# One of the twelve corners of a tap group scaled by GpSimd, six by ScalarE

**Profile.** The page is one execution under the profiler, slowest core; times in us unless marked ns, Lnnn a source line. Parts: engine busy times, 40 slices in busy tenths (PEclk is TensorE's granted clock), DMA queues, the critical chain, the costliest instruction groups (busy, mean ns, idle before and its releaser), DMA issues.

```text
span 656.2 us, 11071 instructions
## 1 busy us (share of the span) xinstructions
PE 514.9 (78%) x3723; PEld 450.2 (69%) x3723; DVE 534.7 (81%) x1609; ACT 373.1 (57%) x1018; POOL 414.7 (63%) x433
## 2 busy tenths in 40 slices
PE   5973776756667888988897999699676989999425
PEld 4663766656665777878786988588565878889324
DVE  5889999767778877997887998688657998888897
ACT  5665676646658666877665887576411322242047
POOL 3047577788777787777777777873057777750042
PEclk9996899879799999989997999989887789999859
DMA  8766566655766668767669667564021193110002
GB/s 260 222 190 201 149 198 202 203 175 175 210 187 203 192 156 247 209 187 204 183 180 241 188 180 209 164 203 104 1 54 31 33 12 68 31 8 1 1 17 112
DMA packets 58197, 94.97 MB, mean 145 GB/s; under 512 B 21916, under 2 KB 36892, under 8 KB 58140
## 3 DMA queue, kind: packets, MB, share of 16 engines
q0 software_dynamic: 25600, 76.50, 41.1%
q1 hardware_dynamic: 32540, 17.75, 12.1%
HBM read 87.49 MB, written 6.71 MB: 144 GB/s over the span
## 4 chain that ended last, share of the span: by engine, by line
POOL 39%; PE 20%; DVE 20%; issue 13%; DMA 4%; ACT 3%; SPq 0%; DVEq 0%; ACTq 0%
POOL arena L483 39%; PE bank L753 7%; DVE x_tok L1604 3%; PE bank L598 3%; DMA arena<-cells,idx_i 2%; PE bank L665 2%; PE bank L742 2%; PE bank L578 2%; PE bank L654 2%; DVE arena L1285 1%; DVE scratch L1286 1%; DVE arena L1311 1%; DVE padded L1313 1%; PE bank L609 1%; DVE arena L1220 1%
## 5 line engine op out<-in xcount | busy, mean ns | idle before, releaser
L483 POOL DMA_INDIRECT arena<-cells,idx_i x288 | 318.4, 1106 | 125.0 <-issue 85.0
L881 ACT ACTIVATE arena<-arena,corner_w 128x128 f32<-128x128 f32 x672 | 206.7, 390 | 99.9 <-DMA arena<-cells,idx_i 99.7
L598 PE MATMUL bank<-ident,arena 128*128 128x128 f32 x1152 | 154.5, 287 | 75.8 <-ACT arena L881 53.8
L598 PEld LDWEIGHTS bank<-ident,arena 128*128 128x128 f32 x1152 | 136.2, 148 | 105.7 <-ACT arena L881 72.6
L1110 DVE TENSOR_TENSOR arena<-arena,corner_w 128x640 f32<-128x640 f32 x96 | 79.2, 825 | 58.8 <-DMA arena<-cells,idx_i 57.8
L501 POOL DMA_INDIRECT padded<-src_rows,pk_src x80 | 79.5, 994 | 28.0 <-issue 23.8
L895 ACT ACTIVATE scratch<-bank,b_sb 128x512 f32<-128x512 f32 x64 | 43.8, 686 | 79.6 <-PE bank L654 79.6
L609 PE MATMUL bank<-dcnw_sb,scratch 128*128 128x128 f32 x576 | 84.4, 285 | 0.0
L609 PEld LDWEIGHTS bank<-dcnw_sb,scratch 128*128 128x128 f32 x576 | 76.4, 202 | 0.0
L665 PE MATMUL bank<-w_sb,scratch 128*128 128x128 f32 x512 | 67.9, 289 | 9.1 <-DVE arena L1152 4.9
L665 PEld LDWEIGHTS bank<-w_sb,scratch 128*128 128x128 f32 x512 | 64.6, 203 | 12.1 <-issue 8.9
(11 more groups left out here) (258 smaller groups left out, 646.2 us busy)
## 6 DMA issues: line engine op xcount, KB each, us to landing
arena<-cells,idx_i POOLq DMA_INDIRECT x288, 3.7
scratch<-in_L_ffn_edge_index_dram SPq DMA_DIRECT2D x32, 128.0 KB, 3.4
padded<-lo_rows SPq DMA_DIRECT2D x8, 320.0 KB, 3.5
chan<-in_x_dram SPq DMA_DIRECT2D x4, 512.0 KB, 4.7
cells<-n_tok SPq DMA_DIRECT2D x4, 512.0 KB, 3.7
out_dram<-chan SPq DMA_DIRECT2D x8, 256.0 KB, 2.0
cells<-n_tok SPq DMA_DIRECT2D x4, 448.0 KB, 4.6
padded<-src_rows,pk_src POOLq DMA_INDIRECT x80, 2.5
```

The lines of the kernel that those rows point to most:

```text
L483: nc.gpsimd.indirect_dma_start(cell[:, u, k, :, :].rearrange("p c f -> p (c f)"), None, squares[t // TB], bass.IndirectOffsetOnAxis(ap=idx ...
L598: mm = nc.tensor.matmul(banks[m % 2][:, j * P:(j + 1) * P], cell[:, t % 2, 3 * g + j, c, :], ident[:, :], is_transpose=True, start=(c == 0 ...
L881: ins = nc.scalar.activation(cell[:, u, k, c, :], cell[:, u, k, c, :], ACT.Copy, scale=corner_w[:, t, k, c:c + 1])
```

**Starting point.**

- time, median of 3 runs: 660.59 us (658.39 to 661.44)
- time of the profiled execution: 657.9 us
- its span: 656.2 us
- busy share of the span: PE, DVE, POOL, ACT: 78%, 81%, 63%, 57%
- chain that ended last: POOL, PE, DVE, "issue": 39%, 20%, 20%, 13%
- first and last gather of corners (L483) start: 39.0 us, 448.9 us

**Reference program.**

```
x = x + dcnv2(ln_c(x))          # change lies here
t = tokens(x);  t = t + experts(ln_t(t), edges)

def dcnv2(x):
    py, px = base + offsets(x)                    # 9 taps for each position
    sampled = g00 * (1 - wy) * (1 - wx) + g01 * (1 - wy) * wx \
            + g10 * wy * (1 - wx) + g11 * wy * wx # g: gathered rows of 128 channels
    return einsum(sampled * mask, dcn_w)
```

**Patch.** GpSimd multiplies corner 0 of each group by its weight, in place. It does this for group m - 2 behind the three gathers of group m, and for the last two groups behind the last gathers. ScalarE starts at corner 1 (six instructions instead of seven). VectorE's five corners are as before. The transposes of a group wait for one more semaphore.

```diff
+        scaled_p = sem("scaled_p")
...
+            def corner(m):
+                t, g = divmod(m, 3)
+                pool.wait_ge(cells_in[3 * (t % 2) + g], 48 * (t // 2 + 1))
+                nc.gpsimd.tensor_scalar(cell[:, t % 2, 3 * g, 0, :], cell[:, t % 2, 3 * g, 0, :],
+                                        corner_w[:, t, 3 * g, 0:1], None, ALU.mult).then_inc(scaled_p, 1)
...
                             .then_inc(cells_in[3 * u + g], 16)
+                    if 3 * t + g >= 2:
+                        corner(3 * t + g - 2)
+            corner(3 * NT - 2)
+            corner(3 * NT - 1)
...
             def turn(m):
                 t, g = divmod(m, 3)
+                pe.wait_ge(scaled_p, m + 1)
                 pe.wait_ge(scaled_a, m + 1)
                 pe.wait_ge(scaled_v, m + 1)
...
                 ac.wait_ge(cells_in[3 * u + g], 48 * (t // 2 + 1))
-                for n in range(BY_ACT):
+                for n in range(1, BY_ACT):
```

**Predicted.** GpSimd was taken to bound the kernel from first to last gather; 96 added scalings cost 63 to 71 us, or 92 to 100 us with gaps. Taking 76 us, it predicted 737 us, between 716 and 765 us.

**Effect.** New time over old: 1.0884, so slower.

The changed kernel takes 719.22 us (median of 10 runs, 716.06 to 722.22), the kernel before 660.76 us (10 runs, 655.39 to 665.19). The ratio is 1.0884, with a 95% interval of 1.0845 to 1.0923: slower by 58.5 us. The profiled executions have spans of 656.2 and 713.4 us, 57.2 us apart.

A forecast was written before the change was run, and what follows sets the result against it.

The forecast's parts named there:

- GpSimd bounds the stretch, so ScalarE's relief brings next to nothing: First to last gather: GpSimd is never idle beyond gaps and 7.5 us of waits; relieving ScalarE of 37 us returns almost nothing.
- A scaling takes 0.66 to 0.74 us, 63 to 71 us in all: Between GpSimd's gathers: 96 added multiplications lie on the path, at 0.66 to 0.74 us each, 63 to 71 us.
- A gap of 0.3 us may come with each: At GpSimd's added scalings: each may also take a gather-like gap of 0.3 us, making 92 to 100 us.
- A scaling may be slow beside a busy VectorE: At GpSimd's added scalings: they could also slow beside a busy VectorE; no size was given.
- The 7.5 us of waits for transposes may vanish: Between GpSimd's gathers: its 7.5 us of waits for TensorE's transposes may vanish, since the gathers come slower.
- What follows the last gather moves back as a whole: Behind the last gather: everything there depends on it and starts later by the whole delay.
- The wait for the group's own transfers is over by then: Ahead of GpSimd's scaling: the group's transfers, issued two groups earlier, should be done, so no wait.
- The strongest way to no loss, scaling hidden in the gaps: In the 0.3 us gaps ahead of gathers: scaling hides there, giving about 654 us; faster by over 0.5% got 0.03.

**Why the prediction was right in its direction and 18 us too high.**

The main cause is GpSimd's own time. Between the first and the last gather GpSimd had no idle time beyond 7.5 us of waits and its fixed gaps, and the change put 96 multiplications there. When GpSimd ran 94 of the same 96 multiplications into a spare tile, with ScalarE back at seven corners and the transposes not held up, the kernel took 714.7 us beside 661.0: 53.7 of the 58.5 us of loss, from GpSimd's instructions alone.

Point by point, of what was forecast:

- *GpSimd bounds the stretch, so ScalarE's relief brings next to nothing.* Right. With ScalarE at six corners and nothing added, the ratio to the kernel before was 1.0014 (0.998 to 1.0048). ScalarE's relief itself was put at 37 us, 96 times the mean of one instruction; its busy time fell by 28.3 us only, as its instructions overlap (672 of 390 ns keep it busy for 206.7 us).
- *A scaling takes 0.66 to 0.74 us, 63 to 71 us in all.* Undisturbed it took 0.63 us in the median, 96 of them 60.8 us; the profile shows 91.3 us, mostly because of collisions with VectorE, below.
- *A gap of 0.3 us may come with each.* This is the first part of the step that failed: the forecast of 76 us lies above the bare 71 us. No such gap came. In the changed kernel's trace an undisturbed scaling began 0.02 us behind a gather, the gap ahead of the next gather shrank from 0.30 to 0.17 us, and that gather took 1.01 instead of 0.95 us. The gaps ahead of gathers fell from 85.0 to 74.4 us in all; against these 10.6 us stand 4.5 us ahead of the scalings and some 6 us of longer gathers (96 times 0.06), so this term is about nothing.
- *A scaling may be slow beside a busy VectorE.* They were, by 30 us, but this was mostly not new. VectorE's bf16 comparison of 128x3584, which builds one-hot rows, stopped GpSimd's gathers for 38.2 us before, and gathers and scalings together for 38.7 us after. With the comparisons cut short in both kernels, from the second of their sixteen rounds on, they took 631.9 and 680.0 us, so the change costs 48.1 us without them and 58.5 us with them: the difference is 10.4 us, not 30. Even this is not all due to collisions: the gathers' waits for TensorE's transposes fell by 10.6 us with the comparisons short (10.8 to 0.2) and by 2.8 us with them whole. No run separates the two.
- *The 7.5 us of waits for transposes may vanish.* 4.7 us stayed, 4.0 of it one wait.
- *What follows the last gather moves back as a whole.* This is the second part of the failed step: the last gather started 61.2 us later, the end came 57.2 us later. GpSimd's next step behind the corners waits for VectorE, and this wait was 20.1 instead of 27.5 us. These 4.0 us are read from one profile each, and no run isolates them; with the comparisons cut short the last gather came 45.8 us later and the end 45.5.
- *The wait for the group's own transfers is over by then.* Right, but for one wait of 1.5 us, behind the last gather.
- *The strongest way to no loss, scaling hidden in the gaps.* It did not happen. The gap behind a scaling shrank by 0.13 us, and 0.06 us of that went into the gather behind it.

The sum in the profile: 60.8 us of bare scaling, 13.7 us more of gathers and scalings beyond their medians (46.0 to 59.7 us, the 6 us behind scalings in it), 10.6 us less of gaps, 2.8 us less of waits for transposes and 4.5 us of gaps and waits ahead of the scalings are 65.6 us for GpSimd's queue. Three scalings (1.9 us) and that wait of 1.5 us lie behind the last gather, which leaves 62.2 us beside the measured 61.2. The step that failed is thus the size of a scaling's net cost: forecast at about 0.79 us (76 us over 96), measured at 0.59 us where nothing collides (3.09 us from gather to gather around it, against 2.50) and 0.61 us over all (58.5 us over 96). That these two lie so close is in part luck: the collisions, the waits for transposes and the time that came back at the end nearly cancel.

One more reading had to be discarded. TensorE's transposes are shown waiting for GpSimd's scaling for 106.3 us in the changed kernel, which looks like a new bottleneck in the wait. With that wait loosened by two groups and the work left in place, the transposes still stood idle for 112.7 us, 84.2 of it for ScalarE, which itself waited for the transfers; the kernel's gain, 4.5 us, was within the noise.

**What to carry to other kernels.**

An engine that issues gathers is busy with them, here about 1 us for each: look at its own queue from the first gather to the last before giving it "spare" work, whatever its busy share over the whole span (63% here). Count an added instruction from start to start, over the neighbours on both sides, and not as duration plus a gap: here 0.63 us of duration cost 0.59 us, as the gap behind it shrank by more than the next gather grew. And where one engine's long instruction stops another, adding work to the stopped engine moves those stops about; the total must be counted over everything in that queue, before and after.

**What the runs showed of the hardware.**

A multiplication of one column on GpSimd took 0.314 us in the median, one of 128 columns 0.633 us: half of the larger one's time was still there with a single column.

VectorE's comparison of two bf16 operands in SBUF stopped GpSimd until its end, at 2.06 us and, read another way, at 3.9 us: 22 of the 23 scalings that started inside the short form ended 0.47 to 0.49 us behind it. The long form cost the kernel 60.2 us for 59.5 us more of VectorE's work. Scalings beside VectorE's search for the largest eight (L1206, one operand) kept 0.62 to 0.63 us in most cases. The Trainium skill, "SBUF — State Buffer", section "Who interferes with whom", says that a VectorE instruction with two inputs in SBUF contends with a GpSimd instruction that reads SBUF, as its second input comes through a read interface that both share. The trace agrees: the pattern of access changed the length of the comparison, 2.06 to 3.9 us, and not the stop. It also agrees in what follows a comparison. VectorE's multiplication of five corners, both inputs in SBUF, prolonged the stop: with the long comparison, 12 scalings ended 0.39 us behind that multiplication. An addition with one input in PSUM (`bank`) did not, in any of the three places where it follows a comparison that holds up a scaling, as these rows of the changed kernel show, where the scaling ends at 326.27 us, 0.48 us behind the comparison and ahead of the addition's end:

```profile
323.76 2.03 DVE L1222 TENSOR_TENSOR padded<-lanes,kept_lohi 128x3584 bf16<-128x3584 bf16 x1
324.71 1.56 POOL L479 TENSOR_SCALAR arena<-arena,corner_w 128x128 f32<-128x128 f32 x1
325.72 0.68 DVE L1165 TENSOR_TENSOR n_tok<-bank,b_sb 128x512 f32<-128x512 f32 x1
```

The gathers are stopped too, though not for all of it: the comparisons' 65 us cost the kernel before 38.2 us by the count in its trace, and a gather held up by one ended 0.82 us behind it. With all but the first two of these 32 cut short, it took 31.7 us less, 631.9 against 663.6 us, without any change to GpSimd.
